# A graph and expert network: the last experts split in two alternating parts, the first 28 tiles routed beside the edge items

### What is the reference?

```python
x = x + gnn0(layernorm(x), src, dst, ...)      # 6250 nodes of 256 values, 100000 edges
x = x + ffn0(layernorm(x), ...)                # 8 experts, the best one for each row

def gnn1(h, edge_index, edge_weight, W, b, W1, b1, W2, b2):
    xw = h @ W
    msgs = xw[col_sl] * norm[:, None]          # edges and self loops
    h7 = segment_sum(msgs, row_sl) + b
    return relu(h7 @ W1 + b1) @ W2 + b2
x = x + gnn1(layernorm(x), ...)

def ffn1(x, Wg, bg, bias, W1, b1, W2, b2):     # 8 experts, 256 -> 512 -> 256
    gate_logits = x @ Wg + bg + bias
    topk_vals, topk_idx = top_k(gate_logits, 2)
    topk_w = softmax(topk_vals)
    h = relu(einsum('td,edh->teh', x, W1) + b1)
    y = einsum('teh,ehd->ted', h, W2) + b2
    return einsum('ted,te->td', y, combine)    # combine: topk_w at topk_idx, else 0
x = x + ffn1(layernorm(x), ...)
```

### Which lines change?

The last experts take both choices of a tile together. Part A has the first 28 tiles (63 slots), part B the other 21 (49 slots): 112 slots, as before. Part A is routed beside the items, from step 518 on; part B behind them. The first 14 slots (`LEAD`) follow the items in numbered steps, six steps apart, with the last heads and the routing of part B between them; the other 98 follow in loops of their own, alternately of B and A. The on-time order runs 813 items, and its flag also asks that the last tile ends by item 813. Rows of x are kept in four buffers of a pair, several buffers become single, and expert weights are loaded beside the first eight pairs. An addition to the output waits for the one before it of its own part. The two gates of a row are chosen per slot with two small VectorE operations.

```diff
-SLOTS1 = 2 * SLOTS0
+TA, LEAD = 28, 14
+TB = T - TA
+SLOTS_A = (2 * TA * P + E1 * (P - 1)) // P
+SLOTS_B = (2 * TB * P + E1 * (P - 1)) // P
+SLOTS1 = SLOTS_A + SLOTS_B
+ON_TIME = 813
...
+        vs.then(v.tensor_scalar(i_int2.bitcast(F32), i_int2.bitcast(F32), float(ON_TIME), None, ALU.min))
         vs.then(v.tensor_tensor(i_int2.bitcast(F32), i_end2, i_int2.bitcast(F32), ALU.is_gt))
...
     def when_on_time(gi, n):
-        step = STEPS_AT[n] if gi < HEADS - 2 else STEP * n
-        return HALVES * min(T, G2 * (gi + 1)) // 2 + MARGIN + SECOND_LAG + step
+        step = STEPS_AT[n] if gi < HEADS - 2 else LAST_STEPS[n] if gi == HEADS - 1 else STEP * n
+        return min(HALVES * min(T, G2 * (gi + 1)) // 2 + MARGIN, ON_TIME) + SECOND_LAG + step
+
+    SLOT_0, SLOT_EVERY = ON_TIME + 3, 6
+    ROUTE_A, ROUTE_B = 518, SLOT_0 + (24 if ON_TIME == ITEMS else 27)
+    GATHER_AT, TURN_AT, COPY_AT, FIRST_AT, HOLD_AT, BIAS_AT, RELU_AT, SECOND_AT, FINISH_AT, ADD_AT = (
+        -15, -2, -1, 2, -9, 4, 5, 11, 13, 15)
...
+    ORDER = list(range(LEAD))
+    for k in range(SLOTS_B):
+        ORDER += [SLOTS_A + k] + ([LEAD + k] if LEAD + k < SLOTS_A else [])
+    FIRST_B = LEAD
...
     def ffn1_scalar():
         regs = {}
-        s.wait_ge(ew_in, EW)
-        s.wait_ge(routed, 4)
-        normed_rows_stored(s)
-        hold_weights(0, regs)
-        for i in range(SLOTS1 + 2):
-            if i < SLOTS1:
-                s.wait_ge(x_tr, T + i + 1)
...
+        for q in range(LEAD, SLOTS1 + 2):
+            if LEAD < q < SLOTS1:
+                copy_turned(q)
+            if q - 2 >= LEAD:
+                relu_hidden(q - 2)
+            hold_weights(q + 1, regs)
...
+    def copy_turned(q):
+        s.wait_ge(x_tr, T + q + 1)
+        if q >= 2:
+            s.wait_ge(h_made, 2 * T + q - 1)
+        s.activation(xt3[:, q % 2, :], turn_bank(q)[:, 0:D], ACT.Copy).then_inc(xt_in, 1)
+
+    def relu_hidden(q):
+        s.wait_ge(biased, 2 * T + q + 1)
+        if q >= 2:
+            s.wait_ge(e_mm, SLOTS0 + q - 1)
+        s.activation(h1t[:, q % 2, :], h1[:, q % 2, :], ACT.Relu).then_inc(ht_s, 1)
...
+    def slot_rows_transposed(q):
+        if q < SLOTS1:
+            m.wait_ge(*slot_rows_in(q))
+            if q >= 2:
+                m.wait_ge(xt_in, T + q - 1)
+            transpose_rows(xg[:, q % NX, 0:D], turn_bank(q)).then_inc(x_tr, 1)
...
+    def second_product(q, regs):
...
+        m.wait_ge(ht_s, T + q + 1)
+        if q >= 2:
+            m.wait_ge(e_y, SLOTS0 + q - 1)
+        for c in range(KH1):
+            last = m.matmul(out_bank(q)[:, 0:D], lhsT=h1t[:, q % 2, c * P:(c + 1) * P],
+                            rhs=w2e[:, ds(at + c * D, D)], start=c == 0, stop=c == KH1 - 1)
+        last.then_inc(e_mm, 1)
 
     def ffn1_tensor():
-        route_tensor(1)
-        m.wait_ge(ew_in, EW)
-        m.wait_ge(routed, 4)
         regs = {}
-        slot_rows_transposed(0)
-        for i in range(SLOTS1 + 1):
-            slot_rows_transposed(i + 1)
-            second_choices_tensor(i)
...
+        for q in range(LEAD, SLOTS1 + 1):
+            if q < SLOTS1:
+                first_product(q)
+            slot_rows_transposed(q + 1)
+            second_product(q - 1, regs)
...
+    def add_rows(q):
+        u = ORDER[q]
...
+        g.wait_ge(f_out, SLOTS0 + q + 1)
+        part = 0 if in_first_part(u) else 1
+        if u > part * SLOTS_A:
+            g.wait_ge(added_of[part], added_before[part] + 16 * (u - part * SLOTS_A))
+        g.indirect_dma_start(out, IndirectOffsetOnAxis(ap=to_row[:, u:u + 1], axis=0), ys1[:, q % YBUFS, :], None,
+                             bounds_check=N - 1, oob_is_err=False, compute_op=ALU.add).then_inc(added_of[part], 16)
```

More of the change, by code:

```diff
@@ L387, in build, with rows_out @@
     y_scattered = [sem(f"expert_rows_scattered{k}") for k in range(4)]
-    def rows_out(l, k, slots):
-        return 16 * (l * len(range(k, SLOTS0, 4)) + len(range(k, slots, 4)))
+    def rows_out(k, slots):
+        return 16 * len(range(k, slots, 4))
     deg_inv = sem("deg_inverted")
@@ L411, in build, with slot_rows_in @@
     f_out = sem("expert_rows_made")
+    rows_added = sem("expert_rows_added")
+    slot_in = [*late_in, *y_scattered[0:2]]
+    in_already = [16 * len(range(k, NGRP, 3)) for k in range(3)] + [rows_out(k, SLOTS0) for k in range(2)]
+    def slot_rows_in(u):
+        return slot_in[u % NX], in_already[u % NX] + 16 * (u // NX + 1)
     body = (P - 1) * EC
@@ L776, in add_sums, with aggregate_vector @@
         v.tensor_tensor(into, sum_bank(l, i)[:, 0:width], into, ALU.add).then_inc(added, 1)
-    def aggregate_vector(l, width, beside):
+    def aggregate_vector(l, width, beside, items=ITEMS):
         lag = (1, SECOND_LAG)[l]
@@ L789, in read_offsets @@
             i = k * 8
-            regs[k] = reg_values(ENG.DVE, toff[i // P:i // P + 1, i % P:i % P + min(8, ITEMS - i)], (T - 1 + l) * AW)
+            regs[k] = reg_values(ENG.DVE, toff[i // P:i // P + 1, i % P:i % P + min(8, items - i)], (T - 1 + l) * AW)
         read_offsets(0)
-        for i in range(ITEMS):
-            if l and i + HOT_LEAD < ITEMS:
+        for i in range(items):
+            if l and i + HOT_LEAD < items:
                 one_hot(i + HOT_LEAD)
@@ L797, in aggregate_vector @@
                 one_hots(i // HOTS + 1)
-            if i % 8 == 1 and (i // 8 + 1) * 8 < ITEMS:
+            if i % 8 == 1 and (i // 8 + 1) * 8 < items:
                 read_offsets(i // 8 + 1)
@@ L802, in aggregate_vector, with aggregate_tensor @@
                 add_sums(l, i - lag, width, regs)
-        for i in range(ITEMS - lag, ITEMS):
+        for i in range(items - lag, items):
             add_sums(l, i, width, regs)
[L805 to L809, removed]
+        v.wait_ge(added, l * ITEMS + items)
+    def aggregate_tensor(l, width, beside, items=ITEMS):
+        rows_in = ring2 if l else ring
+        for i in range(items):
+            nbank = len(sum_banks(l, i))
             if l:
@@ L819, in aggregate_tensor, with aggregate_gpsimd @@
             m.matmul(sum_bank(l, i)[:, 0:width], lhsT=hot,
-                     rhs=ring[:, i % RING, 0:width], start=True, stop=True).then_inc(sum_made, 1)
+                     rhs=rows_in[:, i % RING, 0:width], start=True, stop=True).then_inc(sum_made, 1)
             beside(i)
-    def aggregate_gpsimd(l, table, beside):
+    def aggregate_gpsimd(l, table, beside, items=ITEMS):
         g.wait_ge(fields_out_v, (2, 7)[l])
@@ L1776, in route_tensor, with batches_of, batches_done, columns_of @@
         route_turn(l)
+    def batches_of(l):
+        return -(-2 * (TILES_OF[l][1] - TILES_OF[l][0]) // RB)
+    def batches_done(l):
+        return RBATCHES + (batches_of(1) if l == 2 else 0)
+    def columns_of(l):
+        a, b = TILES_OF[l]
+        return slice(2 * a, 2 * b)
+    def both_counts(l):
+        a, b = TILES_OF[l]
+        n = b - a
+        r_in, r_at = route_buffers(l)[0:2]
+        r_in, r_at = [w.rearrange("p (e t) -> p e t", e=8) for w in (r_in, r_at)]
+        who = chosen[:, columns_of(l)]
+        v.wait_ge(best_done, 2 * len([gi for gi in range(HEADS) if pairs[gi][0] < b]))
+        for c in range(2):
+            at = slice(2 * a + c * n, 2 * a + c * n + n)
+            v.tensor_copy(chosen[:, at], best_at1[:, a:b, c])
+            vs.then(v.tensor_scalar(ids[:, at], row_id[:, a:b], 2.0, float(c - 1), ALU.mult, ALU.add))
+        vs.then(v.tensor_tensor(r_in, who.unsqueeze(1).broadcast_to([P, 8, 2 * n]),
+                                iota[:, 0:8].unsqueeze(2).broadcast_to([P, 8, 2 * n]), ALU.is_equal))
+        v.tensor_reduce(r_cnt, r_in, AX.X, ALU.add).then_inc(r_counted, 1)
+        flat_in, flat_at = route_buffers(l)[0:2]
+        vs.then(v.tensor_tensor_scan(flat_at, flat_in, flat_in, 0.0, ALU.add, ALU.max))
+        v.wait_ge(r_counted, l + 1)
+        vs.then(v.tensor_tensor_scan(r_run, r_cnt, r_cnt, 0.0, ALU.add, ALU.max))
+        vs.then(v.tensor_tensor(r_run, r_run, r_cnt, ALU.subtract))
@@ new lines, in route_bank, with both_count_sums, both_offsets @@
+    def route_bank(l):
+        return bank[(None, 7, 2)[l]]
+    def both_count_sums(l):
+        if l == 1:
+            m.wait_ge(added, ITEMS + ROUTED_FROM)
+        else:
+            m.wait_ge(g_in, HEADS)
+        m.wait_ge(r_counted, l + 1)
+        m.matmul(route_bank(l)[:, 0:8], lhsT=ones[:, :], rhs=r_cnt, start=True, stop=True)
+        m.matmul(route_bank(l)[:, 8:16], lhsT=tri[:, :], rhs=r_cnt, start=True, stop=True).then_inc(r_summed, 1)
+    def both_offsets(l):
+        v.wait_ge(r_summed, l + 1)
+        vs.then(v.tensor_scalar(r_int, route_bank(l)[:, 0:8], float(P - 1), None, ALU.add))
+        vs.then(v.tensor_scalar(r_int, r_int, 7, None, ALU.arith_shift_right))
+        vs.then(v.tensor_copy(r_tiles, r_int))
+        vs.then(v.tensor_tensor_scan(r_end, ones[:, 0:8], r_tiles, 0.0, ALU.mult, ALU.add))
+        vs.then(v.tensor_tensor(r_off, r_end, r_tiles, ALU.subtract))
```

(226 more changed lines are left out.)

441 lines of the change are left out of this document (221 added, 220 removed).

### What did one profiled run look like?

The page is one execution under the profiler, slowest core; times in us unless marked ns, Lnnn a source line. Parts: engine busy times, 40 slices in busy tenths (PEclk is TensorE's granted clock), DMA queues, the critical chain, the costliest instruction groups (busy, mean ns, idle before and its releaser), DMA issues. The chain is left out here.

```text
span 3740.9 us, 50072 instructions
## 1 busy us (share of the span) xinstructions
PE 2838.9 (76%) x13577; PEld 2137.3 (57%) x13577; DVE 2368.5 (63%) x6179; ACT 1320.2 (35%) x3355; POOL 2169.9 (58%) x2178
## 2 busy tenths in 40 slices
PE   7667676888787779996887666666666666689999
PEld 5344444666666555555776344444444444479998
DVE  6677787777888786655655555555555555654443
ACT  6334555666666554441111011111111111134554
POOL 2666666666666644403555666666666666446666
PEclk9889877898999989997998677777777777799999
DMA  6333333333333335534555344344434334623444
GB/s 195 89 90 92 88 89 90 91 90 93 93 90 92 92 90 173 157 130 126 168 171 155 94 119 117 116 118 118 119 116 119 109 117 118 113 46 60 68 67 60
DMA packets 209866, 405.73 MB, mean 108 GB/s; under 512 B 48293, under 2 KB 131838, under 8 KB 209328
## 3 DMA queue, kind: packets, MB, share of 16 engines
q0 software_dynamic: 124624, 303.07, 31.1%
q1 hardware_dynamic: 83136, 97.49, 7.9%
q10 hardware_dynamic: 1824, 1.84, 0.2%
HBM read 316.98 MB, written 88.96 MB: 109 GB/s over the span
## 5 line engine op out<-in xcount | busy, mean ns | idle before, releaser
L819 PE MATMUL bank<-ring_or_weights,normed 128*128 128x257 f32 (+1 forms) x3320 | 1141.5, 460 | 621.4 <-DVE acc_or_weights L776 316.7
L819 PEld LDWEIGHTS bank<-ring_or_weights,normed 128*128 128x128 f32 x3320 | 655.7, 223 | 968.6 <-issue 843.0
L776 DVE TENSOR_TENSOR acc_or_weights<-bank,acc_or_weights 128x257 f32 (+1 forms) x1660 | 700.8, 422 | 781.0 <-remote 486.7
L833 POOL DMA_INDIRECT ring_or_weights<-gather_table,item_other_node x830 | 795.3, 958 | 450.1 <-issue 220.2
L833 POOL DMA_INDIRECT ring_or_weights<-scaled_and_whole_rows,item_other_node x830 | 790.5, 952 | 426.1 <-issue 226.6
L764 DVE TENSOR_SCALAR normed<-iota_row,item_local_node,item_weight 128x128 f32<-128x128 f32 x830 | 288.0, 348 | 6.9 <-issue 6.9
L1139 ACT ACTIVATE acc_or_weights<-iota_row,ring_or_weights 128x128 f32<-128x128 f32 x782 | 284.9, 391 | 7.0
L2368 POOL DMA_INDIRECT out_rows<-normed x112 | 178.0, 1589 | 124.3 <-DVE normed L2243 94.1
L1077 PEld LDWEIGHTS bank<-normed 128*128 128x128 f32 x1564 | 228.3, 209 | 21.3 <-issue 4.6
L1063 ACT ACTIVATE normed<-normed,edge_records_by_src 128x64 f32<-128x64 f32 x784 | 208.0, 339 | 82.0 <-DVE normed L1038 52.4
L1910 PE MATMUL bank<-acc_or_weights,normed 128*128 x896 | 218.4, 399 | 24.0 <-issue 17.2
(11 more groups left out here) (365 smaller groups left out, 4173.0 us busy)
## 6 DMA issues: line engine op xcount, KB each, us to landing
hidden_rows<-normed SPq DMA_DIRECT2D x49, 512.0 KB
ring_or_weights<-gather_table,item_other_node POOLq DMA_INDIRECT x830
ring_or_weights<-scaled_and_whole_rows,item_other_node POOLq DMA_INDIRECT x830
acc_or_weights<-in_L_ffn_Wd SPq DMA_DIRECT2D x8, 1024.0 KB
acc_or_weights<-in_L_ffn_W SPq DMA_DIRECT2D x16, 512.0 KB
hidden_rows<-x_rows SPq DMA_DIRECT2D x7, 896.0 KB
gather_table<-normed SPq DMA_DIRECT2D x24, 258.0 KB
normed<-scaled_and_whole_rows SPq DMA_DIRECT2D x24, 256.0 KB
```

The costliest lines, as they stand in the source:

```text
L776: v.tensor_tensor(into, sum_bank(l, i)[:, 0:width], into, ALU.add).then_inc(added, 1)
L819: m.matmul(sum_bank(l, i)[:, 0:width], lhsT=hot, rhs=ring[:, i % RING, 0:width], start=True, stop=True).then_inc(sum_made, 1)
L833: g.indirect_dma_start(ring[:, i % RING, 0:D], None, table, IndirectOffsetOnAxis(ap=gidx[:, i:i + 1], axis=0)).then_inc(ring_in[i % RING], 16)
```

### How long did it take before?

| what | value |
| --- | --- |
| median of 3 runs | 3748.59 us (3745.04 to 3754.05) |
| profiled execution, its own time | 3742.66 us |
| span of the profiled execution | 3740.9 us |
| mean granted TensorE clock | 0.871 |
| TensorE, VectorE, GpSimd, ScalarE busy, of the span | 76%, 63%, 58%, 35% |
| product of the last item begins, its addition begins | 3256.80 us, 3257.61 us |
| last head's last step ends, routing of first choices begins | 3263.6 us, 3263.53 us |
| list of first choices complete, first gather of a slot | 3291.2 us, 3291.51 us |
| first product of the first slot begins | 3296.1 us |
| last second product of a slot begins | 3730.47 us |

### Did it help?

Run time went up by 2.6%.

The changed kernel takes 3848.03 us (median of 9 runs, 3837.73 to 3856.52), the kernel before 3747.82 us (median of 10): ratio 1.0265, 95% interval 1.0246 to 1.0284. It is slower by 100 us. The profiled execution after took 3856.81 us, its span is 3855.1 us.

A forecast was written before the change was run, and what follows sets the result against it. GpSimd's gathers bound the items, TensorE's waits for copy and relu the last 98 slots. Span 3258 - 25 + 15 + 85 + 480 + 7 = 3820 us; with the median 6 to 8 us above, 3827 us, range 3775 to 3875.

The forecast's parts named there:

- The size of the pause: In each of the last 98 slots, TensorE idles 1.2 us waiting for copy and relu; slot about 4.9 us, before 3.73.
- The 98 slots: Loop of the remaining slots behind the first 14: about 4.9 us each, 98 times, 480 us in the sum.
- The first 14 slots: Behind the items, with last head and second routing between: 85 us, 52 by their pace, some 33 routing products and waits.
- The 17 items left out: Second graph layer, running at GpSimd's gather pace of 1.46 us per item: 17 fewer items save 25 us.
- the routing beside the items: Hot-matrix routing steps put beside items, where TensorE and VectorE are 65% and 57% busy: an estimated 15 us back.
- The reserve for a lower clock: A TensorE with pauses might be granted a lower clock (0.78 at 65% busy), adding up to 35 us.
- The strongest way to be not slower: Copy and relu do not stand in the wait, 98 slots keep 3.73 us: about 3712 us; faster by over 0.2% given 8%.

### Why was the prediction right, and where its sum fell short?

The main cause: in the loop of the last 98 slots TensorE makes first product q, transposes of q+1, second product q-1, while ScalarE copies the turned rows of q+1 ahead of the relu of q-1. ScalarE's instructions run in their order, so the relu that the second product needs cannot begin until the transposes just ahead of that product are done. A slot takes 5.07 us where it took 3.73 us before, and the kernel 3848.03 us where it took 3747.82 us. With ScalarE's two instructions exchanged and nothing else, the changed kernel took 3722.23 us, not 3848.03 us; with the transposes put ahead of the first product instead, 3731.55 us. And that order alone, put into the kernel before, took it from 3744.81 us (its median beside that run) to 3878.86 us.

The Trainium skill, page "PSUM — Partial Sum Buffer", section "Engine vs sequencer instructions", says that the queues of ScalarE, VectorE and GpSimd are strictly first in, first out, and that matmuls start in program order. The trace agrees: the relu that began at 3607.22 us had had its input since 3602.50 us, and it still stood behind a copy that waited 3.22 us.

Forecast were 3827 us (range 3775 to 3875); measured are 3848 us, 21 us more. Step by step:

- The size of the pause. The prediction said 1.2 us per slot and a slot of about 4.9 us; measured are 1.34 and 5.07 us. From the begin of the transposes to the begin of the second product it is 1.46 us (3606.52 to 3607.98), before 0.22 us (3452.19 to 3452.41): 1.24 us of wait, as read from the copy, the relu and the signals. The other 0.10 us lies behind it: from the begin of the second product to TensorE's next instructions it is 1.83 us, before 1.73 us. The eight matmuls of a second product show as 1.99 us behind a pause and as 1.89 us without one. The prediction had no term for that.
- The 98 slots were put at 480 us; from the first product of the first of them (3350.73 us) to the end of the last second product (3848.6 us) it is 498 us. These 18 us are the largest miss of a term of the sum.
- The first 14 slots with the last head and the second routing between them were put at 85 us. From the product of the last item (3261.84 us) to the first product of slot 14 (the first of the last 98) it is 89 us, most of it ahead of 3330 us, in which heads and the routing of part B stand between ten slots. The prediction did not name the wait that comes behind: once the routing is done (3330 us), the chain of waits of the changed kernel runs through additions to the output, each of which waits until the one before it has landed:

```profile
3333.44 3.87 DMA out_rows<-edge_positions,normed
...
3337.43 0.55 issue
...
3338.00 0.19 issue
3338.19 3.81 DMA out_rows<-edge_positions,normed
...
3342.12 0.55 issue
...
3342.88 3.88 DMA out_rows<-edge_positions,normed
```

- That is one addition per 4.7 us, where TensorE could do a slot in 3.73 us. The chain reaches TensorE late and costs it little: first products still began every 3.73 us from 3334.20 to 3345.40 us, and the next one, of slot 14, 5.33 us behind the last of them. All 14 first slots are of one part; in the alternating loop a part has an addition only every second slot, and the wait disappears: with either of the two orders mended, slots of that loop took 3.73 to 3.74 us. The Trainium skill, page "DMA: Bandwidth & Descriptors", section "Rules for kernel authors", gives the reason for such a wait: an accumulating DMA reads its destination and writes it later, and what another writes in between is lost. No run here shows such a loss; the traces show only what the wait costs.
- The 17 items left out were put at 25 us, and 15 us were put back for the routing beside the items: 10 us less. In the trace the gathers span 1198.0 us (2044.65 to 3242.64) against 1212.9 us before (2033.68 to 3246.61), 15 us less. But the product of the last item came 19.2 us behind the last gather, before 10.2 us; counted from the first gather to that product, 6 us are saved. Both figures are of single executions: in the two kernels with a mended order, whose code ahead of the last 98 slots is that of the changed kernel, the gathers span 1190.6 and 1193.6 us. How much of it is the routing beside the items was not isolated.
- The reserve for a lower clock was not needed: the granted clock in the loop is 1.00 (2.4 GHz) at 78% busy.
- The strongest way to be not slower (the 98 slots keep 3.73 us, about 3712 us) did not come about, but as a sum it was nearly right: with ScalarE's two instructions exchanged the kernel took 3722 us. The rest of the change is worth 26 us, 0.7% (ratio 0.9929 to the kernel before).

That the total came out only 21 us off is in part luck. The span of the profiled execution was put at 3820 us and is 3855.1 us, 35 us more: 18 us of the 98 slots, 4 us of the first 14, 3 us of the items, and 11 us because the second layer's gathers began later in this execution (2044.65 us, before 2033.68 us), which the prediction did not forecast. Against it, the median of the changed kernel lies 7 us below the span of its profiled execution, where 7 us above were added.

The account of the 100 us: 98 slots times 1.34 us are 131 us lost, and the two kernels with a mended order (transposes first, relu first) give back 116 and 126 us of it. Against it stand the 26 us (23 us against the median beside that run) that the rest of the change brings: earlier slots, a routing beside the items and fewer items. Of these only the items were taken back by themselves: with the transposes first and all 830 items the kernel took 3748.59 us, 17 us more than with 813. Part of the 11 us by which the gathers begin later is scatter between executions, as the two kernels with a mended order, the same up to that place, begin them at 2039.76 and 2040.25 us; whether the change has a part in the rest was not followed up.

### What carries over to other kernels?

When a loop is pipelined over two engines that run in order, write both orders side by side and ask of each wait what stands ahead of the signal on the other engine. An instruction that is not needed yet, ahead of one that is, passes its own wait on: here 1.0 us of ScalarE work became 1.34 us of a full TensorE in 98 slots and hid a gain of 26 us. Here the better cure was at the queue that carries the signal, with the urgent instruction first there: 3722 us, against 3732 us with the transposes moved on TensorE, which asks for the gathered rows earlier.

### What did the runs show of the hardware?

- The granted clock did not follow the busy share alone. The loop with a pause of 1.1 us in each 5.07 us kept clock 1.00 at 78% busy; the stretch from 3300 to 3350 us, at 90% busy, had 0.93 on average, and the stretch of items, at 66% busy, 0.77. Within that middle stretch TensorE waited 6.0 us at once, from 3297.5 to 3303.5 us, and the clock read 0.57 from 3300 to 3305 us and 1.00 again from 3310 us on.
- An indirect addition of 128 rows of 1 KB to the output took 3.8 to 3.9 us from the begin of its issue to its landing, and 4.7 us from one to the next when they wait for each other.
